# A last batch of attention outside the loop, without the work for a next one

**Trace summary.** The page is one execution under the profiler, slowest core; times in us unless marked ns, Lnnn a source line. Parts: engine busy times, 40 slices in busy tenths (PEclk is TensorE's granted clock), DMA queues, the critical chain, the costliest instruction groups (busy, mean ns, idle before and its releaser), DMA issues. The chain is left out here.

```text
span 2174.7 us, 47381 instructions
## 1 busy us (share of the span) xinstructions
PE 1845.8 (85%) x13740; PEld 951.4 (44%) x13741; DVE 1792.1 (82%) x2971; ACT 1341.3 (62%) x2574; POOL 804.7 (37%) x1257
## 2 busy tenths in 40 slices
PE   1788797988569899899899899899899899866997
PEld 1465575666323333333333333333333333334665
DVE  3988988889689889889889889889889889874554
ACT  1656555656317677677667767767767667753554
POOL 2444444446433433433433334334334334330222
PEclk9878978779759999999999999999999999986998
DMA  6711121111243333333333323323323323321100
GB/s 213 300 63 54 62 73 57 62 54 70 90 77 56 61 56 55 62 55 55 64 53 55 66 51 55 69 48 55 71 47 55 73 45 55 73 54 31 27 27 21
DMA packets 78624, 145.02 MB, mean 67 GB/s; under 512 B 43443, under 2 KB 56256, under 8 KB 78578
## 3 DMA queue, kind: packets, MB, share of 16 engines
q1 hardware_dynamic: 76242, 140.12, 28.8%
q0 software_dynamic: 2336, 4.35, 0.6%
HBM read 47.58 MB, written 48.46 MB: 44 GB/s over the span
## 5 line engine op out<-in xcount | busy, mean ns | idle before, releaser
L1674 ACT ACTIVATE pT<-ps_s 128x512 f32<-128x512 f32 (+1 forms) x1664 | 903.8, 596 | 403.9 <-PE ps_s L1609 380.2
L1719 DVE TENSOR_REDUCE mx<-ps_m 128x2 f32<-128x800 f32 (+1 forms) x1047 | 1005.0, 990 | 129.0 <-PE ps_m L1565 117.3
L1577 PE MATMUL ps_o<-pT,V 128*32 128x256 f32 (+1 forms) x6672 | 521.2, 391 | 0.0
L1565 PE MATMUL ps_m<-stack,qblk 64*128 64x400 f32 (+1 forms) x2094 | 415.1, 396 | 69.1 <-DVE mx L1719 47.3
L1609 PE MATMUL ps_s<-qblk,stack 64*128 64x512 f32 (+1 forms) x1664 | 395.8, 472 | 38.1 <-ACT pT L1674 34.0
L1450 POOL TENSOR_TENSOR qblk<-stack,own 128x1024 fp32r<-128x1024 f32 x68 | 128.9, 1896 | 594.4 <-DMA stack<-parts 507.3
L1565 PEld LDWEIGHTS ps_m<-stack,qblk 64*128 64x128 f32 x2094 | 199.2, 187 | 252.0 <-DVE mx L1719 165.3
L1609 PEld LDWEIGHTS ps_s<-qblk,stack 64*128 64x128 f32 (+1 forms) x1664 | 152.6, 180 | 266.7 <-ACT pT L1674 248.8
L1577 PEld LDWEIGHTS ps_o<-pT,V 128*32 128x32 f32 (+1 forms) x6672 | 138.3, 108 | 195.3 <-issue 123.3
L430 POOL TENSOR_TENSOR dB<-du,b_sb 128x1024 f32<-128x1024 f32 x56 | 163.1, 2913 | 156.4 <-ACT b_sb L664 154.2
L1460 POOL TENSOR_TENSOR V<-vn,bv 128x32 f32<-128x32 f32 (+1 forms) x884 | 187.8, 251 | 10.6 <-POOL qblk L1450 8.5
(11 more groups left out here) (303 smaller groups left out, 2055.1 us busy)
## 6 DMA issues: line engine op xcount, KB each, us to landing
stack<-parts SPq DMA_DIRECT2D x272, 116.1 KB, 3.4
x_slots<-zero SPq DMA_DIRECT2D x32, 516.0 KB, 6.9
kq<-k_dram SPq DMA_DIRECT2D x18, 800.5 KB, 5.9
vn<-v_dram SPq DMA_DIRECT2D x17, 832.0 KB, 4.5
stack<-parts SPq DMA_DIRECT2D x136, 100.1 KB, 3.4
v_dram<-pick SPq DMA_DIRECT2D x16, 832.0 KB, 3.4
k_dram<-pick SPq DMA_DIRECT2D x16, 800.5 KB, 3.5
keys<-in_ctx_dram SPq DMA_DIRECT2D x16, 384.0 KB
```

The costliest lines, as they stand in the source:

```text
L1565: pe.matmul(ps_m[:, place, strip, 0:cols], qblk[rows, g, head, P * tile:P * tile + P], stack[rows, g, k0:k0 + cols], start=True, stop=True ...
L1577: last = pe.matmul(ps_o[32 * h:32 * h + 32, g % 2, :], V[0:r, kt, HG * g + h, :], pT[0:r, s % (2 * PAIRED), h, :], start=(kt == 0), stop=( ...
L1674: act.activation(pT[0:r, step % (2 * PAIRED), 2 * i:2 * i + 2, :], ps_s[0:r, half % 3, :, :], ACT.Exp, scale=DK ** -0.5).then_inc(S["exps" ...
L1719: dve.tensor_reduce(out=mx[:, par, first:first + HG + 1:HG, quarter], in_=ps_m[:, place, :, 0:QUARTER[quarter][1]], op=ALU.max, axis=AX.X) ...
```

**Timings so far.**

- time, median of 3 runs: 2175.98 us (2175.08 to 2182.93)
- the profiled execution: time, span: 2176.6 us, 2174.7 us
- TensorE, VectorE, ScalarE, GpSimd busy: 85%, 82%, 62%, 37% of the span
- first and last normalization of an attention batch (`a_st`, 17 with the first pass of the loop): 650.9 and 1940.3 us
- TensorE, VectorE, ScalarE busy between 1800 and 1900 us: 90.66, 89.52, 71.49 of 100 us
- granted clock there; between 1950 and 2000 us: 1.00; 0.58
- the VectorE operation just ahead of the last `a_rstd` (2 elements per partition): 0.17 us

**Reference program.**

```python
qh = (q @ Wq + bq).reshape(B, LQ, HEADS, D_K).transpose(0, 2, 1, 3)
kh = (k @ Wk + bk).reshape(B, LKV, HEADS, D_K).transpose(0, 2, 1, 3)
vh = (v @ Wv + bv).reshape(B, LKV, HEADS, D_K).transpose(0, 2, 1, 3)
scores = jnp.einsum('bhqd,bhkd->bhqk', qh, kh) * scale
attn = jax.nn.softmax(scores, axis=-1)
out = jnp.einsum('bhqk,bhkd->bhqd', attn, vh)
concat = out.transpose(0, 2, 1, 3).reshape(B, LQ, D_MODEL)
return concat @ Wo + bo
```

**Patch.** The loop of each engine's program runs 15 times, and the body is written out once more behind it for the last batch. This written-out batch leaves out the maxima of the next batch with their rounds (`max` 4), the rounds `x` and `q` for the next queries, the loads of keys, values and stacks, and GpSimd's split and spreads. The counts that the engines wait for at the stage's end are lower by what is left out. ScalarE's loop is cut in the same way and has nothing left out.

```diff
+NEXT_ONLY = (("x", 0), ("q", 0), ("max", 4))
+LAST_ORDER = [r for r in ORDER if r not in NEXT_ONLY]
...
+    if isinstance(b, int) and b == NB:
+        return (NB - 1) * len(ORDER) + len(FIRST_ROUNDS) + len(LAST_ORDER) + ORDER.index((kind, n)) + 1
+    order = LAST_ORDER if isinstance(b, int) and b == NB - 1 else ORDER
+    return b * len(ORDER) + len(FIRST_ROUNDS) + order.index((kind, n)) + 1
...
+        LAST_PLACES = [None if w is None or w in NEXT_ONLY or not isinstance(w, tuple) and w >= BUNITS else w for w in PLACES]
...
         @block.sync
...
-            with nc.Fori(0, NB, engines=[mybir.EngineType.SP], hint_back_edge=True) as b:
+            def batch(b, last):
+
                 fill_row_at = lambda k: fill_row(round_of(b, "max", k), k % G4)
-                sp.wait_ge(S["v_ready"], b * (4 * KT) + 4 * KT)
-                load_v((b + 1) % NB)
+                if not last:
+                    sp.wait_ge(S["v_ready"], b * (4 * KT) + 4 * KT)
+                    load_v(b + 1)
                 fill_row_at(1)
-                sp.wait_ge(S["parts_ready"], b * 4 + 8)
-                sp.wait_ge(S["scores"], b * HALVES + 2 * KT)
-                fill_stack(b + 1, 0)
-                load_k((b + 2) % NB)
+                if not last:
+                    sp.wait_ge(S["parts_ready"], b * 4 + 8)
+                    sp.wait_ge(S["scores"], b * HALVES + 2 * KT)
+                    fill_stack(b + 1, 0)
+                    load_k((b + 2) % NB)
                 fill_row_at(2)
-                sp.wait_ge(S["scores"], b * HALVES + 4 * KT)
-                fill_stack(b + 1, 1)
+                if not last:
+                    sp.wait_ge(S["scores"], b * HALVES + 4 * KT)
+                    fill_stack(b + 1, 1)
                 fill_row_at(3)
-                sp.wait_ge(S["scores"], b * HALVES + 6 * KT)
-                fill_stack(b + 1, 2)
-                fill_row_at(4)
-                sp.wait_ge(S["scores"], b * HALVES + 8 * KT)
-                fill_stack(b + 1, 3)
+                if not last:
+                    sp.wait_ge(S["scores"], b * HALVES + 6 * KT)
+                    fill_stack(b + 1, 2)
+                    fill_row_at(4)
+                    sp.wait_ge(S["scores"], b * HALVES + 8 * KT)
+                    fill_stack(b + 1, 3)
+
+            with nc.Fori(0, NB - 1, engines=[mybir.EngineType.SP], hint_back_edge=True) as b:
+                batch(b, False)
+            batch(NB - 1, True)
             for g in range(G4):
-                sp.wait_ge(stack_in[g], 128 * (NB + 1))
-            sp.wait_ge(S["row_in"], ROW_IN * (G4 * NB + 1))
-            sp.wait_ge(S["k_in"], 16 * (NB + 2))
-            sp.wait_ge(S["v_in"], 16 * (NB + 1))
+                sp.wait_ge(stack_in[g], 128 * NB)
+            sp.wait_ge(S["row_in"], ROW_IN * G4 * NB)
+            sp.wait_ge(S["k_in"], 16 * (NB + 1))
+            sp.wait_ge(S["v_in"], 16 * NB)
...
         @block.gpsimd
...
-            with nc.Fori(0, NB, engines=[mybir.EngineType.Pool], hint_back_edge=True) as b:
+            def batch(b, last):
+
                 for g in range(G4):
                     pool.wait_ge(stack_in[g], b * 128 + 128)
-                pool.wait_ge(S["k_in"], b * 16 + 32)
-                pool.wait_ge(S["bank_free"], round_of(b, "q", 0))
-                split(b * 4 + 4)
-                pool.wait_ge(S["v_in"], b * 16 + 32)
+                if not last:
+                    pool.wait_ge(S["k_in"], b * 16 + 32)
+                    pool.wait_ge(S["bank_free"], round_of(b, "q", 0))
+                    split(b * 4 + 4)
+                    pool.wait_ge(S["v_in"], b * 16 + 32)
                 for g in range(G4):
                     if g == 1:
 
-                        pool.wait_ge(S["bank_full"], round_of(b, "x", 0))
+                        if not last:
+                            pool.wait_ge(S["bank_full"], round_of(b, "x", 0))
                         pool.wait_ge(S["ln_steps"], b * LN_STEPS + LN_STEPS)
                         copy_x(b - 1, b * 2 + 3)
                         pool.tensor_tensor(out=pre.xsc[:, :, 0:D], in0=xs[:, :, :], in1=unit_col[:, 0:1].unsqueeze(2).to_broadcast([P, 2, D]),
...
                         pool.wait_ge(S["xsc_ready"], b + 1)
                         pool.sem_inc(S["sending"], 1)
                         send_rows(pool, pre)
-                        pool.wait_ge(S["bank_full"], round_of(b, "turn", 0))
-                        copy_x((b + 2) % NB, b * 2 + 4)
-                    pool.wait_ge(stack_in[g], b * 128 + 256)
-                    pool.wait_ge(S["scores"], b * HALVES + 2 * KT * (g + 1))
-                    spread_q(g, b * 4 + g + 5)
-                    pool.wait_ge(S["pv"], pv_done(b, KT * g + KT - 1))
-                    spread_v(g, b * (4 * KT) + KT * (g + 5))
+                        if not last:
+                            pool.wait_ge(S["bank_full"], round_of(b, "turn", 0))
+                            copy_x((b + 2) % NB, b * 2 + 4)
+                    if not last:
+                        pool.wait_ge(stack_in[g], b * 128 + 256)
+                        pool.wait_ge(S["scores"], b * HALVES + 2 * KT * (g + 1))
+                        spread_q(g, b * 4 + g + 5)
+                        pool.wait_ge(S["pv"], pv_done(b, KT * g + KT - 1))
+                        spread_v(g, b * (4 * KT) + KT * (g + 5))
                 pool.wait_ge(pre.sems["scattered"], b * SENT + SENT)
                 pool.sem_inc(pre.sems["sent"], 1)
 
+            with nc.Fori(0, NB - 1, engines=[mybir.EngineType.Pool], hint_back_edge=True) as b:
+                batch(b, False)
+            batch(NB - 1, True)
...
         @block.tensor
...
             def pair_rounds(s, b):
 
-                if s in ROUNDS:
+                if s in ROUNDS and not (isinstance(b, int) and b == NB - 1 and ROUNDS[s] in NEXT_ONLY):
                     kind, n = ROUNDS[s]
                     bank_round(kind, n, round_of(b, kind, n), b)
 
-            with nc.Fori(0, NB, engines=[mybir.EngineType.PE], hint_back_edge=True) as b:
+            def batch(b, last):
+
                 for t in range(STEPS // 2):
                     todo = units_at(t)
                     for step in (2 * t, 2 * t + 1):
...
                             pe.matmul(ps_s[0:r, (2 * step + strip) % 3, :, :], stack[rows, g, P * kt:P * kt + r],
                                       qblk[rows, g, 2 * strip:2 * strip + 2, :], start=True, stop=True).then_inc(S["scores"], 1)
                         for w in todo[:2:2] if step == 2 * t else todo[2:][-2::2]:
-                            units(w, b)
+                            if not last or w < BUNITS:
+                                units(w, b)
                         if step == 2 * t:
                             pair_rounds(2 * t, b)
                         for old in attended(step):
...
                                 attend(b, old // KT, old % KT)
                         if step == 2 * t:
                             for w in todo[2:-2:2]:
-                                units(w, b)
+                                if not last or w < BUNITS:
+                                    units(w, b)
                     pair_rounds(2 * t + 1, b)
+
+            with nc.Fori(0, NB - 1, engines=[mybir.EngineType.PE], hint_back_edge=True) as b:
+                batch(b, False)
+            batch(NB - 1, True)
             for step in range(-PAIRED, 0):
                 attend(NB - 1, G4 - 1, KT + step)
-            pe.wait_ge(S["reduced"], NB * BUNITS + AHEAD)
+            pe.wait_ge(S["reduced"], NB * BUNITS)
...
         @block.vector
...
             def pair_drain(s, b):
 
-                if s in ROUNDS:
+                if s in ROUNDS and not (isinstance(b, int) and b == NB - 1 and ROUNDS[s] in NEXT_ONLY):
                     kind, n = ROUNDS[s]
                     drain(kind, n, round_of(b, kind, n), b)
 
-            with nc.Fori(0, NB, engines=[mybir.EngineType.DVE], hint_back_edge=True) as b:
+            def batch(b, last):
+
                 for t in range(STEPS // 2):
                     todo = units_at(t)
+                    if last:
+                        todo = [w for w in todo if w < BUNITS]
                     for w in todo[:2:2]:
                         reduce(w, b)
                     pair_drain(2 * t, b)
...
                             route(b, step - CHOOSE_AT)
                         if SLOT_AT < step <= SLOT_AT + 4:
                             route(b, step - SLOT_AT + 6)
+
+            with nc.Fori(0, NB - 1, engines=[mybir.EngineType.DVE], hint_back_edge=True) as b:
+                batch(b, False)
+            batch(NB - 1, True)
```

More of the change, by code:

```diff
@@ L1146, in round_of @@
 def round_of(b, kind, n):
-    return b * len(ORDER) + len(FIRST_ROUNDS) + ORDER.index((kind, n)) + 1
+    if isinstance(b, int) and b == NB:
+        return (NB - 1) * len(ORDER) + len(FIRST_ROUNDS) + len(LAST_ORDER) + ORDER.index((kind, n)) + 1
+    order = LAST_ORDER if isinstance(b, int) and b == NB - 1 else ORDER
```

(12 more changed lines are left out.)

**Predicted.** The prediction took TensorE, VectorE and ScalarE to share the attention loop's limit, 1.58 us a step. Its terms, 7 + 2.4 + 1.7, about 11 us saved, led to 2165 us, between 2158 and 2173.

**After the run.** The kernel needs nearly the same time, 0.49% less.

The changed kernel takes 2166.88 us (median of 9 runs, 2158.15 to 2173.4) against 2177.3 us for the kernel before (9 runs, 2170.8 to 2182.93). The ratio is 0.9951 with a 95% interval of 0.9931 to 0.9972, so about 10.7 us less, between 6 and 15. The profiled execution took 2171.87 us with a span of 2169.7 us, 5.0 us less than the one of before.

What follows compares the result with a forecast made beforehand.

Steps and rivals of the forecast that it cites:

- The stage's end: End of the attention stage: without GpSimd's last spread 2.4 us less, and `a_rstd` without its GpSimd neighbour another 1.7 us.
- Both named parts: At the attention stage's end: GpSimd's needless last value spread, 2.4 us, and `a_rstd` beside the `qblk` spread, 1.7 us.
- the stage ends with VectorE, 2.4 us earlier: Attention stage's end: without the spread, VectorE's last normalization at 1945.17 us ends it, instead of GpSimd at 1947.57 us.
- The maxima: Last 36% of the last batch, about 19 steps: 23 VectorE reductions dropped, about 7 us gained, less if rounds or routing wait.
- the gain per step: Attention steps without maxima, late in the last batch: 1.58 us falls to an estimated 1.2 us, 0.38 us each.
- The limit that remains is the one that was named: Steps without maxima: ScalarE's 1.09 us and TensorE's 1.12 us a step, with turnarounds between them, estimated at 1.2 us.
- The dropped loads, split and rounds: Earlier in the last batch: this work was hidden behind other work, so dropping it gives perhaps 0.5 us.
- code run once would not stall: Unrolled last batch: fetch stalls on all engines, 20 us giving 2185 us, held unlikely; slower by over 0.5% had 0.06.

**Why the total came out as predicted and its terms did not.**

The change makes the kernel 10.7 us faster (ratio 0.9951, interval 0.9931 to 0.9972), and about 11 us were predicted, at 2165 us; measured were 2166.88. That the total came out is luck: its terms missed in both directions, and their errors nearly cancelled.

The main cause of the gain is the end of the attention stage, where GpSimd finished last with a spread for a batch that nobody reads. With GpSimd's loop alone changed so that only that last spread is left out, and all maxima kept, the kernel became 8.7 us faster (ratio 0.9960, 0.9943 to 0.9976). In the trace the stage's end, from the last copy of attention results to the first matmul of the experts' stage, shrank from 15.89 to 7.78 us, with the whole change and with this part alone alike. Writing out GpSimd's last batch does not do it: where it was written out with the last spread kept, the end took 14.25 and 15.32 us.

- **The stage's end was predicted at 4.1 us and measured 8.1.** Both named parts were right: GpSimd ended 2.4 us after VectorE, and the 1.88 us of the tiny `a_rstd`, which ran beside a GpSimd operation of 1.89 us, became 0.16 us once GpSimd was idle. The page "SBUF — State Buffer" of the Trainium skill says under "Terms" that VectorE and GpSimd share a pair of ports, held for a whole instruction, so that the other engine fully blocks; that equal length and the 0.16 us agree with it. Where the last batch was written out with all its work, the spread began just behind VectorE's last operation, and `a_rstd` took 0.16 us with the spread still there, so it is the overlap that costs. The step that failed is "the stage ends with VectorE, 2.4 us earlier": it let the next stage follow each engine after the same delay. It began 3.83 us after GpSimd's last operation, and begins 0.33 us after VectorE's, which is 3.5 us more. With the last spread kept in straight code the delay was 3.10 and 3.11 us, so at most 0.7 us of it come from leaving the loop. The last 0.5 us is the clock of four matmuls in between, 0.50 before and 1.00 after.
- **The maxima were predicted to give 7 us and gave 4.0.** The step that failed is the gain per step, taken as 1.58 - 1.2 = 0.38 us: the rate was mis-sized on both sides. The trace of before has 17 steps from the score matmul at 1906.96 us to that at 1933.15 us, 1.54 us each, not the 1.58 that a window of 90 us gave; after the change the same steps take 22.01 us, 1.295 each, not 1.2. The 4.0 us are those of the last two quarters of the batch, 37.0 us before and 33.1 after; with the last batch written out and all its work kept they took 38.0 us, so that by this count it is 4.9. Leaving out GpSimd's last spread alone gave nothing there (37.3 us). The limit that remains is the one that was named, ScalarE and TensorE taking turns. Timeline of two such steps after the change:

```profile
1912.98 0.50 PE L1634 MATMUL ps_s<-qblk,stack 64*128 64x512 f32 x2
...
1913.41 0.64 PE L1601 MATMUL ps_o<-pT,V 128*32 128x256 f32 x8
...
1913.57 1.09 ACT L1706 ACTIVATE pT<-ps_s 128x512 f32<-128x512 f32 x2 [0.16 <-PE ps_s L1634]
...
1914.22 0.50 PE L1634 MATMUL ps_s<-qblk,stack 64*128 64x512 f32 x2 [0.17 <-ACT pT L1706]
...
1914.66 0.64 PE L1601 MATMUL ps_o<-pT,V 128*32 128x256 f32 x8
1914.82 2.26 ACT L1706 ACTIVATE pT<-ps_s 128x512 f32<-128x512 f32 x4 [0.16 <-PE ps_s L1634]
...
1915.47 0.44 PE L1634 MATMUL ps_s<-qblk,stack 64*65 64x512 f32 x2 [0.17 <-ACT pT L1706]
```

A step takes 1.24 to 1.25 us here: the scores wait for an exponential, the next exponentials for the scores, with 0.16 us of idle ScalarE in between. Most steps that take longer have a round in them, which makes up the difference to 1.295.

- **The dropped loads, split and rounds were to give 0.5 us in the first half of the batch; it lost 2.1 us.** The step that failed is that code run once would not stall: the prediction named such stalls as the way to a slower kernel, priced them at 20 us and held them unlikely, because the loop's exit showed no gap. They came, but small. Rows of ScalarE, VectorE and TensorE after the change:

```profile
1872.35 0.50 PE L1634 MATMUL ps_s<-qblk,stack 64*128 64x512 f32 x2
...
1872.94 0.60 ACT L1706 ACTIVATE pT<-ps_s 128x512 f32<-128x512 f32 x1 [0.61 <-PE ps_s L1634]
...
1875.44 1.57 ACT L1706 ACTIVATE pT<-ps_s 128x512 f32<-128x512 f32 x3 [1.90 <-PE ps_s L1634]
...
1886.49 0.50 PE L1634 MATMUL ps_s<-qblk,stack 64*128 64x512 f32 x2
...
1887.79 0.16 DVE L1838 TENSOR_TENSOR a_rstd<-a_rr 128x2 f32<-128x2 f32 x1 [1.49 <-issue]
...
1889.55 0.45 PE L1589 MATMUL ps_m<-stack,qblk 64*128 64x402 f32 x2 [1.31 <-DVE mx L1755]
```

ScalarE's next exponential began 1.9 us after the one before it ended, though both halves of the scores stood since 1872.85 us, and the same wait, 1.87 to 1.94 us, stands at this place in all three kernels with a written-out batch and not where ScalarE loops (waits of 1.91 and 2.33 us in the batch of before ended with the scores that they were for); VectorE waited 1.49 us ahead of `a_rstd` for nothing that the profile shows, and TensorE then 1.31 us for VectorE. Blocks of instructions arrived at 1872 to 1874 us and at 1886 to 1888 us. The granted clock in the second quarter of that batch was 0.92, against 1.00 before: it was 0.50 from about 1892 to 1895 us, behind a stretch from 1888 to 1890 us in which TensorE was busy for 0.69 us. This is part of the loss; the quarter's 167 TensorE matmuls filled 18.82 us instead of 17.17. Instruction fetches from 1850 to 1950 us, after (queue, packets, MB, share of 16 engines):

```profile
q8 instruction: 6, 0.10, 0.4%
q14 instruction: 6, 0.05, 0.2%
```

The same view before:

```profile
q8 instruction: 1, 0.02, 0.1%
q14 instruction: 1, 0.01, 0.0%
```

Writing out the last batch with all its work kept makes that batch 4.1 us longer (82.71 against 78.59 us), 3.2 of them in its first half. The removed work thus gave about 1 us there, if one profile each is trusted; with the last spread put back the first half lost 4.6 us instead of 2.1, so the price is known only roughly. The section on instruction fetch mechanics of the page "Runtime: NRT & Kernel Launch" of the Trainium skill says that straight code streams in blocks of 16 KiB and that crossing into the next one is mostly hidden. The trace agrees in part: the blocks of that size came on one queue (q8, 0.10 MB in 6 packets), and none of them in the two stretches with the stalls; there blocks of the other queue arrived (q14, 0.05 MB in 6 packets), and beside them the engines stood still. No run varied the fetches alone, so it is not shown that they cause the stalls.

- **Nothing was predicted for the experts' stage, and it begins 2.8 us shorter.** The prediction had no term for it. In the loop kernel VectorE stood still before its first `x_lo` there, beside another fetch of instructions. Timeline of VectorE before:

```profile
1970.57 0.06 DVE L2190 MEMSET e_rr<- 128x3 f32 x1
1973.94 0.29 DVE L2156 TENSOR_TENSOR x_lo<-e_ps_t,x_hi 128x128 fp32r<-128x128 f32 x1 [3.31 <-issue]
```

With the last batch written out alone:

```profile
1972.94 0.29 DVE L2199 TENSOR_TENSOR x_lo<-e_ps_t,x_hi 128x128 fp32r<-128x128 f32 x1 [0.53 <-ACT x_hi L2112]
```

The wait is 3.31 us where VectorE leaves a loop ahead of the stage, 3.15 us where GpSimd's loop alone was changed, and 0.53 us in all three kernels with VectorE's batch written out. Writing out thus took a wait away here and put others into the batch, net +0.8 us in the trace of the kernel that leaves nothing out (ratio 1.0009, 0.9992 to 1.0027).

So 8.1 + 4.0 - 2.1 + 2.8 = 12.8 us by the traces, against 7 + 4.1 us as predicted (the 0.5 us were named but not added), and 10.7 us measured. What stays open: what fills the 3.1 us after GpSimd's last operation (the profile's spans on GpSimd are rough), what holds ScalarE and VectorE in the stalls, and whether the change lengthens the low clock of the experts' stage (46.6 us against 39.1 us to the first row written out, in one profile each). Over all runs the mean granted clock is 0.926 for the changed kernel and for the one before.

**What to carry to other kernels.**

At a stage's end look for the engine that finishes last, however idle it is on average, and at the delay behind it: dropping GpSimd's last needless spread gave 8.7 us of a 10.7 us change. Writing a loop's last pass out can have a price, 4.1 us in a batch of 79 us here, of which the next stage gave 2.8 us back; the run with only GpSimd's loop written out paid almost none of it (78.99 us). Relieving one of three engines near the limit gives only the step to the next limit, 1.54 to 1.295 us, over the steps where the work was.

**What the runs showed of the hardware.**

The next stage began 3.1 to 3.8 us after GpSimd's last operation where GpSimd ended last (three kernels), and 0.3 us after VectorE's where VectorE did (two kernels). In the first and only pass of straight code ScalarE and VectorE stalled by 1.5 to 2.3 us at a time beside fetches of instructions. The executions of one kernel differ with the mean granted clock: of the changed kernel's, the fastest, 2158.15 us, had 0.932, the slowest, 2173.4 us, 0.921. That spread of 15 us is wider than the whole effect, so single profiles mislead here and stretches cut from the traces had to carry the attribution.
